# Second attention of a fused two-layer kernel: sums of squares as two single-pass products, with all engines reordered

## What was changed

The squares are still computed by ScalarE into `sq`. VectorE then copies them into `sq_hi`, rounded to fp32r, GpSimd subtracts the copy from the squares into `sq_lo`, and TensorE sums both with two fp32r products into one PSUM tile. The order of the instructions of every engine in a step is new. The second head of a pair is turned one step later than before, and the reciprocals of the two sums of a head are one instruction, with the scaling on GpSimd in two instructions (128 and 256 columns) in place of one.

```diff
@@ SBUF
+        blocks = sb("blocks", [P, P], F32R)
+        sq_lo = over("sq_lo", xT_at, [P, 2 * S], F32R)
+        sq_hi = over("sq_hi", work_at + (3 * H2 * D2 + 2 * S) * 4, [P, 2 * S], F32R)
-        rblk = sb("rblk", [P, 2, 2, 3])
+        rblk = sb("rblk", [P, 2, 2, ST])
@@ GpSimd, b_normalize
-                    pr = prob2[:, h % 4, :].rearrange("q (n s) -> q n s", n=3)
-                    nc.gpsimd.tensor_tensor(pr, pr, rblk[:, p % 2, t, :].unsqueeze(2).broadcast_to([P, 3, P]),
-                                            ALU.mult).then_inc(b_pn, 1)
+                    for i, cols in enumerate((slice(0, P), slice(P, 3 * P))):
+                        pr = prob2[:, h % 4, cols]
+                        last = nc.gpsimd.tensor_tensor(pr, pr, rblk[:, p % 2, t, i:i + 1].broadcast_to([P, (i + 1) * P]), ALU.mult)
+                    last.then_inc(b_pn, 1)
@@ GpSimd
+            def b_low_squares(n):
+                pool.wait_ge(b_sq_hi, n + 1)
+                if n >= 1:
+                    pool.wait_ge(b_n_ps, n)
+                nc.gpsimd.tensor_tensor(sq_lo[:, :], sq[:, :, :].rearrange("p a s -> p (a s)"), sq_hi[:, :].bitcast(F32),
+                                        ALU.subtract).then_inc(b_sq_lo, 1)
...
+            for n in range(3):
+                b_low_squares(n)
             for b in range(NB):
                 for p in range(NP):
                     b_normalize(b, p, b > 0, b < NB - 1)
+                    if b * NP + p + 3 < NB * NP:
+                        b_low_squares(b * NP + p + 3)
@@ TensorE, b_norms
-                pe.wait_ge(b_sq, b * NP + (p + 1))
+                pe.wait_ge(b_sq_lo, b * NP + (p + 1))
...
-                nc.tensor.matmul(N2[:, :], blockones[:, :], sq[:, :, :].rearrange("p a s -> p (a s)"),
-                                 start=True, stop=True).then_inc(b_n_ps, 1)
+                nc.tensor.matmul(N2[:, :], blocks[:, :], sq_hi[:, :], start=True, stop=False)
+                nc.tensor.matmul(N2[:, :], blocks[:, :], sq_lo[:, :], start=False, stop=True).then_inc(b_n_ps, 1)
@@ TensorE, a step
+                    b_scores(b, p, first)
+                    if not first or p >= 2:
+                        b_turn_probs(*back(b, p, 2), 1, False)
                     if more:
                         b_norms(nb, np_, False, p == NP - 2 and not last_batch)
-                    b_scores(b, p, first)
                     if ahead:
+                        b_project_qk(ab, ap)
                         b_project_v(ab, ap, first and p < 3)
+                    if p == NP - 3 and not last_batch:
+                        b_turn_x(b + 1, False)
                     if turn:
                         b_turn_probs(*back(b, p, 1), 0, first and p == 1)
-                    if ahead:
-                        b_project_qk(ab, ap)
-                    if p == NP - 3 and not last_batch:
-                        b_turn_x(b + 1, False)
+                    if not first and p == 2:
+                        b_epilogue(b - 1, p)
                     if not first or p >= 2:
                         if ahead:
                             pe.wait_ge(b_v, ab * NP + (ap + 1))
                         b_values(*back(b, p, 2), first and p == 2)
-                    if turn:
-                        b_turn_probs(*back(b, p, 1), 1, False)
-                    if not first:
+                    if not first and p != 2:
                         b_epilogue(b - 1, p)
@@ ScalarE
             def b_squares(b, p):
                 act.wait_ge(b_qk_ps, b * NP + (p + 1))
+                if not isinstance(b, int) or b * NP + p >= 1:
+                    act.wait_ge(b_sq_lo, b * NP + p)
@@ ScalarE, b_exp_head
                 act.wait_ge(b_m, b * H2 + (h + 1))
+                if t == 1 and (not first or p >= 2):
+                    act.wait_ge(b_t, b * H2 + (h - 3))
@@ ScalarE, a step
-                    if not first or p >= 3:
-                        b_out(*((b, p - 3) if p >= 3 else (b - 1, p - 3 + NP)), first)
                     if more:
                         b_norms(nb, np_)
+                    if ahead:
+                        b_squares(ab, ap)
+                        b_load_v(ab, ap)
+                    if p == NP - 3 and not last_batch:
+                        b_turned_x(b + 1)
                     if not first:
                         b_epilogue_early(b - 1, p)
-                    if ahead:
-                        b_load_v(ab, ap)
-                    b_exp_head(b, p, 0)
+                    b_exp_head(b, p, 0, first)
                     if not first:
                         b_epilogue_mid(b - 1, p)
                     if p in (0, 2) and not last_batch:
                         b_rsqrt(p // 2, b + 2)
-                    if ahead:
-                        b_squares(ab, ap)
-                    if p == NP - 3 and not last_batch:
-                        b_turned_x(b + 1)
-                    b_exp_head(b, p, 1)
+                    if not first or p >= 2:
+                        b_out(*((b, p - 2) if p >= 2 else (b - 1, p - 2 + NP)), first)
+                    b_exp_head(b, p, 1, first)
@@ VectorE
+            def b_high_squares(b, p):
+                dve.wait_ge(b_sq, b * NP + (p + 1))
+                if not isinstance(b, int) or b * NP + p >= 1:
+                    dve.wait_ge(b_n_ps, b * NP + p)
+                nc.vector.tensor_copy(sq_hi[:, :], sq[:, :, :].rearrange("p a s -> p (a s)")).then_inc(b_sq_hi, 1)
@@ VectorE, b_sums
-                nc.vector.reciprocal(rblk[:, p % 2, t, 0:2], sums[:, p % 2, t, :])
-                nc.vector.reciprocal(rblk[:, p % 2, t, 2:3], sums[:, p % 2, t, 1:2]).then_inc(b_rec, 1)
+                nc.vector.reciprocal(rblk[:, p % 2, t, :], sums[:, p % 2, t, :]).then_inc(b_rec, 1)
@@ VectorE, a step
+                    b_maxes(b, p, 0)
+                    b_maxes(b, p, 1)
+                    if not first or p >= 1:
+                        b_sums(pb, pp, 1)
+                    if not first or p >= 2:
+                        b_turned(*((b, p - 2) if p >= 2 else (b - 1, p - 2 + NP)), 1)
+                    if more:
+                        b_normalize_qk(nb, np_)
+                    if ahead:
+                        b_high_squares(ab, ap)
+                    if not first or p >= 1:
+                        b_turned(pb, pp, 0)
+                    b_sums(b, p, 0)
                     if not first:
                         b_epilogue_early(b - 1, p, link)
                     if p in (0, 2) and not last_batch:
                         b_norm_x(b + 1, p, link)
-                    if not first or p >= 1:
-                        b_sums(pb, pp, 1)
-                    b_maxes(b, p, 0)
-                    b_maxes(b, p, 1)
-                    if not first or p >= 1:
-                        b_turned(pb, pp, 0)
-                    b_sums(b, p, 0)
-                    if more:
-                        b_normalize_qk(nb, np_)
-                    if not first or p >= 1:
-                        b_turned(pb, pp, 1)
```

More of the change, by code:

```diff
@@ L119, in sandwich_kernel @@
         xh = sb("xh", [P, ST, P])
+        xT_at = (nc.sbuf_base + 31) // 32 * 32
         xT = sb("xT", [P, 2, S])
+        sq_lo = over("sq_lo", xT_at, [P, 2 * S], F32R)
         shared_at = (nc.sbuf_base + 31) // 32 * 32
@@ L219, in sandwich_kernel @@
         b_w_hi, b_w_lo, b_hT_hi, b_hT_lo = (sem("b_" + n) for n in ("w_hi", "w_lo", "hT_hi", "hT_lo"))
+        s_blocks, b_sq_hi, b_sq_lo = sem("s_blocks"), sem("b_sq_hi"), sem("b_sq_lo")
         b_mv, b_lnv, b_rstd = ([sem(f"b_{n}{i}") for i in range(3)] for n in ("mv", "lnv", "rstd"))
@@ L410, in b_normalize @@
                 for t in range(2):
-                    if more and p == NP - 3 and t == 1:
+                    if more and p == NP - 3 and t == 0:
                         b_low_hT(b + 1)
@@ L746, in b_norms @@
                     pe.wait_ge(b_hT_hi, b + 2)
-                pe.wait_ge(b_sq, b * NP + (p + 1))
+                pe.wait_ge(b_sq_lo, b * NP + (p + 1))
+                if start:
+                    pe.wait_ge(s_blocks, 1)
                 if not start:
                     pe.wait_ge(b_ln, b * NP + p)
-                nc.tensor.matmul(N2[:, :], blockones[:, :], sq[:, :, :].rearrange("p a s -> p (a s)"),
-                                 start=True, stop=True).then_inc(b_n_ps, 1)
+                nc.tensor.matmul(N2[:, :], blocks[:, :], sq_hi[:, :], start=True, stop=False)
+                nc.tensor.matmul(N2[:, :], blocks[:, :], sq_lo[:, :], start=False, stop=True).then_inc(b_n_ps, 1)
             def b_scores(b, p, first):
@@ L855, in _ @@
             b_batch(NB - 1, False, True)
+            b_turn_probs(NB - 1, NP - 2, 1, False)
             b_turn_probs(NB - 1, NP - 1, 0, False)
@@ L1038, in b_out @@
             def b_out(b, p, first):
-                if p == 0 and not first:
+                if p == 0 and (not isinstance(b, int) or b > 0):
                     act.wait_ge(b_y, b)
@@ L1058, in b_norms, with b_exp_head @@
```

(15 more changed lines are left out.)

## The computation

```
h = layernorm(x, ln_g, ln_b)
q, k, v = (h @ W for W in (Wq, Wk, Wv))          # each to (B, 16, 256, 64)
q = q / sqrt(sum(q * q, -1) + 1e-12) * q_scale
k = k / sqrt(sum(k * k, -1) + 1e-12) * k_scale
logits = where(causal, q @ k.T * 10, -1e9)
out = softmax(logits) @ v
out = out.transpose(0, 2, 1, 3).reshape(B, S, 1024) @ Wo
h = layernorm(out, ln_g, ln_b)
gate = softmax(h @ gate_w + gate_b)
moe = sum over e of gate[e] * (gelu(h @ w1[e] + b1[e]) @ w2[e] + b2[e])
x = x + layernorm(layernorm(moe, ln_g, ln_b))
```

## Where the time went without the edit

| what | value |
|---|---|
| median time | 1400.98 us |
| profiled execution, its own time | 1403.19 us |
| span of the profiled execution | 1401.4 us |
| second attention, from the first to the last product with blockones | 321.1 to 981.6 us |
| granted clock there | 1.00 |
| busy from 716 to 758 us (one batch), PE / DVE / ACT / POOL | 41.85 / 31.61 / 36.33 / 16.58 us |
| one batch, from L750 at 715.63 us to L750 at 757.52 us | 41.89 us |
| output projection L793, in one step of a batch | 3.57 us |
| scaling of a head's probabilities, L416 on GpSimd | 828 ns |

### Its profile

How to read it: one execution, slowest core, us unless ns; L and a number is a source line. 1 busy time by engine, 2 the same in 40 slices (tenths; PEclk the granted TensorE clock), 3 DMA queues, 4 the chain that set the end, 5 groups by cost and what they waited for, 6 DMA issues and landing times.

```text
span 1401.4 us, 28923 instructions
## 1 busy us (share of the span) xinstructions
PE 1309.3 (93%) x9158; PEld 927.4 (66%) x9158; DVE 1031.8 (74%) x3961; ACT 1086.6 (78%) x2706; POOL 476.2 (34%) x579
## 2 busy tenths in 40 slices
PE   4999999948999999999999999999799999999994
PEld 2566666525666676676666676767587877787773
DVE  4688888725777777777777777776467888878886
ACT  2588888747898888888888889888487777777772
POOL 2032223153334433334433334443222233323323
PEclk9999999978999999999999999999899999999997
DMA  2000000020000000000000000000041111111200
GB/s 68 3 4 4 4 4 4 4 77 1 9 8 7 7 8 0 7 7 7 7 7 0 7 7 7 7 0 1 9 101 46 53 43 55 53 53 41 58 23 16
DMA packets 26628, 29.21 MB, mean 21 GB/s; under 512 B 2045, under 2 KB 16951, under 8 KB 26551
## 3 DMA queue, kind: packets, MB, share of 16 engines
q1 hardware_dynamic: 26550, 28.22, 7.1%
HBM read 25.46 MB, written 2.23 MB: 20 GB/s over the span
## 4 chain that ended last, share of the span: by engine, by line
PE 81%; DVE 6%; ACT 6%; issue 3%; POOL 2%; DMA 1%; SPq 0%; POOLq 0%; ACTq 0%; DVEq 0%
PE twin L876 11%; PE twin L887 10%; PE bank L750 9%; PE twin L770 6%; PE bank L780 6%; PE bank L633 5%; PE twin L793 4%; PE twin L572 4%; PE twin L761 3%; PE twin L759 3%; PE twin L566 3%; PE bank L740 2%; PE twin L726 2%; PE twin L727 2%; PE twin L728 2%
## 5 line engine op out<-in xcount | busy, mean ns | idle before, releaser
L416 POOL TENSOR_TENSOR shared<-shared,rblk 128x384 f32<-128x384 f32 x256 | 211.9, 828 | 402.2 <-DVE rblk L1347 402.2
L1131 ACT ACTIVATE twin<-twin,vcols 128x512 f32<-128x512 f32 x256 | 171.6, 670 | 83.5 <-PE twin L876 81.7
L1436 DVE TENSOR_TENSOR hid_lo<-twin,hid_hi 128x512 fp32r<-128x512 f32 x256 | 166.3, 686 | 64.5 <-ACT hid_hi L1138 59.6
L1207 DVE TENSOR_REDUCE nm<-twin 128x4 f32<-128x1024 f32 x128 | 156.8, 1225 | 54.9 <-PE twin L566 48.3
L442 POOL TENSOR_TENSOR khat<-khat,rr 128x512 f32<-128x512 f32 x56 | 72.7, 1298 | 263.4 <-DVE rr L1453 263.4
L1352 DVE COPY shared<-twin 128x384 f32<-128x384 f32 x256 | 142.1, 555 | 13.0 <-PE twin L770 3.5
L978 ACT ACTIVATE hTres<-twin 128x1024 f32<-128x1024 f32 x128 | 131.7, 1030 | 20.7 <-PE twin L572 20.4
L1138 ACT CAST hid_hi<-twin 128x512 fp32r<-128x512 f32 x256 | 147.7, 614 | 0.0
L750 PE MATMUL bank<-sq,blockones 128*128 128x512 f32 x256 | 137.1, 617 | 4.6 <-ACT sq L1046 2.2
L770 PE MATMUL twin<-ident,shared 128*128 128x128 f32 x768 | 133.0, 282 | 3.4 <-POOL shared L416 1.8
L1337 DVE CUSTOM_DVE_ANT_0 shared<-twin,causal 128x128 f32<-128x128 f32 x256 | 73.2, 286 | 77.2 <-issue 76.1
(11 more groups left out here) (175 smaller groups left out, 3301.7 us busy)
## 6 DMA issues: line engine op xcount, KB each, us to landing
work<-gates_t SPq DMA_DIRECT2D x64, 256.0 KB, 3.2
fin<-in_L_ffn_w SPq DMA_DIRECT2D x16, 256.0 KB, 2.8
xres<-in_L_attn_x SPq DMA_DIRECT2D x4, 512.0 KB, 6.8
out<-fin SPq DMA_DIRECT2D x8, 256.0 KB, 2.4
stk<-nmT SPq DMA_DIRECT2D x64, 8.0 KB
wqkvo<-in_L_ffn_Wq SPq DMA_DIRECT2D x1, 512.0 KB, 3.6
wqkvo<-in_L_ffn_Wk SPq DMA_DIRECT2D x1, 512.0 KB, 4.9
wqkvo<-in_L_ffn_Wv SPq DMA_DIRECT2D x1, 512.0 KB, 5.3
```

The lines of the kernel that those rows point to most:

```text
L416: nc.gpsimd.tensor_tensor(pr, pr, rblk[:, p % 2, t, :].unsqueeze(2).broadcast_to([P, 3, P]), ALU.mult).then_inc(b_pn, 1)
L1131: nc.scalar.activation(HB[c][:, :], HB[c][:, :], ACT.Gelu_apprx_tanh, bias=vcols[:, b1_at:b1_at + 1], scale=1.0).then_inc(c_gelu, 1)
L1207: nc.vector.tensor_reduce(dst, SR[:, :].rearrange("p (t i s) -> p t i s", t=2, i=ST), X_AXIS, ALU.max, negate=True).then_inc(a_max, 1)
L1436: nc.vector.tensor_tensor(hid_lo[:, s % 2, c, :], HB[c][:, :], hid_hi[:, s % 2, c, :].bitcast(F32), ALU.subtract).then_inc(c_lo, 1)
```

## On the chip

The kernel now needs 6.3% more time.

The changed kernel takes 1488.72 us (median of 4, 1486.48 to 1490.48) against 1399.99 us (median of 4), a ratio of 1.063 (95% interval 1.061 to 1.065): 89 us slower. The span of the profiled execution went from 1401.4 to 1485.7 us. The first and last products for the sums of squares stand at 318.2 and 1062.2 us, 744 us apart; before it was 660.5 (321.1 to 981.6). So 83.5 of the 84 us lie in the second attention.

What follows compares the result with a forecast made beforehand. It took a closed ring through ScalarE, VectorE and GpSimd, no longer TensorE, to bound ordinary steps; 7 x 4.65 + 7.75 + 0.8 gave about 41.1 us a batch, 12 us less over 16: 1389 us, range 1364 to 1418.

Steps and rivals of the forecast that it cites:

- single durations: Second attention: two products about 0.48 us replacing 0.86, rounding copy 0.35 to 0.6, GpSimd subtraction 1.30, split scaling 0.2 more a head.
- the ring through the split: Second attention, one product to the next through ScalarE, VectorE and GpSimd's remainder: 4.6 to 4.85 us, bounding ordinary steps instead of TensorE.
- 4.65 us for ordinary steps: Second attention: seven steps a batch without output projection, each put at 4.65 us against 4.60 us for an ordinary step before.
- about 0.8 us stays lost: Second attention, around the turning of the next input, where ScalarE has about 1 us extra: some 0.8 us lost a batch.
- the sum for the step with the output projection: Second attention, one step a batch with 3.57 us of output projection: hides the wait for the remainder, gains 0.4 us, takes 7.75.
- The strongest way to the other side: Second attention: rounding copy takes 0.6 us, VectorE's traffic slows GpSimd's subtraction, product to product reaches 4.95, batch 43.2, kernel 1422 us.
- the prediction's main sum: Second attention: a batch as 7 x 4.65 + 7.75 + 0.8, about 41.1 us, 0.75 less; 12 us over 16 batches.

## Afterwards

### Why the prediction was wrong

The prediction was 1389 us, between 1364 and 1418, faster with a chance of 0.56; the kernel took 1488.72 us against 1399.99. It charged the new orders of the instructions with nothing but 0.8 us a batch, and they are the main cause. With only the split undone (one fp32 product again, no rounding copy and no subtraction) and every new order kept, the kernel took 1486.8 us: all of the loss is still there.

One batch of the kernel after, 47.7 us against 41.9, adds up like this: TensorE's own work at the full clock fell by 3.5 us; its idle time rose from 0.15 to 8.0 us, of which 3.8 are waits for VectorE's copy of a turned head, 3.7 waits for ScalarE's copy of V and 0.5 a wait for the transposed input of the gates; and in 12 of 16 batches the granted clock fell, which cost about 1.5 us. For the remainder that GpSimd makes for the split TensorE did not wait at all in that batch, and 1.0 us in all from 328 to 1060 us. The steps are numbered 0 to 7 here; "ordinary" ones have no projection of the output and no extra work.

Point by point:

- **Right: single durations.** Two single-pass products take 0.48 us in the chain, where the fp32 one takes 0.86. The rounding copy takes 0.42 us (estimated 0.35 to 0.6), the subtraction on GpSimd 1.27 (taken as 1.30), the scaling of a head in two instructions 0.40 and 0.62 us against 0.83 (0.2 us more was said), and TensorE's work of the whole kernel fell by 36 us.
- **Right in kind, not what bounded: the ring through the split.** The prediction saw product, Ln, Exp, normalization, rounding copy, subtraction, next product, and put it at 4.6 to 4.85 us. In a kernel with VectorE's early part put back and V's copy ahead of the squares the trace shows exactly that chain, 4.77 us around. In the changed kernel no full step is as short as that.
- **Wrong: "4.65 us for ordinary steps".** The seven steps beside the one with the output projection came to 7 x 4.65 + 0.8 = 33.35 us in the sum, and take 39.6. The new order of TensorE puts the product behind the scores, and the values behind V's copy, which ScalarE now makes behind Ln, Exp and squares. With one fp32 product that ring takes 5.25 us a step. With the split it takes 4.86, as the two products are 0.4 us shorter. The same step took 4.6 to 4.7 us before. The gain of 0.4 us is real, but it is taken off a ring that the reordering had made longer by more than that. Even with V projected and copied early, one product and VectorE's early part put back, ordinary steps stood at 4.99 us, on a chain of product, Ln, Exp, normalization, scores, turn, V's projection, product: as long as the product stands behind the scores, the scores of one step hold up the product for the next.
- **Wrong, and the largest single piece: "about 0.8 us stays lost" for all the extra work of a batch.** The prediction looked at ScalarE's extra work around the input only. The change put all of VectorE's extra work (early and late part of the epilogue, statistics and normalization of the next input) in one piece ahead of the maxima, and the copy of the second turned head behind them. In step 4, which follows both normalizations, TensorE waited 1.91 us for that copy, and in most batches then ran at a granted clock of 0.54 for 3.7 us; the step took 7.99 us then and 6.46 without the fall, 4.91 before. With only the early part and the statistics put back ahead of the maxima of their own step, the kernel took 1451.8 us, 37 us less, with a clock of 1.00.
- **Off: the sum for the step with the output projection.** 7.75 us was predicted, 8.06 measured; before it was 8.16.
- **The strongest way to the other side named the wrong mechanism.** It had a slower rounding copy and subtraction, for 1422 us. Both took what the prediction's main sum had expected of them.

The account of the 89 us by what was put back: about 37 are the place of VectorE's early part, an estimated 18 of them through the clock. The remaining 52 are shared by the product behind the scores, V's place, and the copy behind the maxima. That copy was shown in one order, with V handled early (47 us less there by moving it, partly through the clock, whose mean rose from 0.96 to 1.00). The other two could not be priced apart: copying V ahead of the squares took away 2.7 us of waits a batch and gained nothing (1491.0 us), since the waits for the copy of the turned head and three of the other steps grew; and the only order tried with the product ahead of the scores, with one fp32 product, still took 1440.4 us. Putting the turn of the second head back where it was, in the kernel with VectorE's early part back and V's copy ahead of the squares, made it slower, 1478.9 against 1447.1 us; whether the later turn costs something in the order of the change itself is open. The scaling on GpSimd in two instructions was not tried alone; the chain of waits of one batch does not touch it. The split in the old order of the instructions was not tried either, so whether it would have gained there is open too.

### What to carry to other kernels

When one engine is full and sets the pace, its order looks free, because its own sum does not change; but each instruction moved behind another that waits for a different engine can close a ring across steps. Before moving the first instruction of a step, follow what it feeds around to its next instance, through every engine that works in order, and add up the durations: here that ring, and not the sum of any engine, gave 5.25 us with one fp32 product and 4.86 with two short ones. Put an engine's occasional extra work where nobody waits for what stands behind it, and never in one piece ahead of the instruction that frees a shared buffer.

### What the runs showed of the hardware

- After a wait of TensorE of 1.91 us in step 4 the granted clock fell to 0.54 over the next 3.7 us in one batch, and the same four groups took 3.54 instead of 2.02 us. It fell so in 12 of the 14 middle batches, and stayed at 1.00 in the other two behind the same wait; the step took 6.46 us there and up to 8.0 with the fall. With VectorE's early part put back TensorE waited 1.25 us and was busy 4.54 of 5.79 us in that step, at 1.00; with V handled early and the copy of the turned head ahead of the maxima it was busy 5.37 of 7.13 us in step 5, at 1.00 too. Where the clock fell, it cost about 1.5 us, nearly as much again as the wait.
- One fp32 product of 512 columns and two single-pass ones differ by 0.38 us on the chain (0.86 against 0.48), and the two need 0.42 us of VectorE and 1.27 us of GpSimd ahead of them. In neither of the two pairs of kernels with closely matched orders did the split gain time: 1488.7 with it and 1486.8 us without in the order of the change, 1491.4 and 1458.4 us with V early. In both pairs the kernel with the split had the falls of the clock (0.97 or 0.98, and 0.96) and the other did not (1.00); in the first pair a batch at the full clock took 46.2 us with the split and 47.2 without.
- GpSimd, busy only 45% of the span, still held up TensorE in the kernel with V early and the split kept: three subtractions in a row (1.26, 1.23 and 0.69 us) stood between TensorE and its next projection.
